# Normalisation scales by halves, and GpSimd as issuer of the maxima's rows in the second cross-attention

## The edit

The scales are made for 16 tiles at a time. Those of tiles 0 to 15 are made at the end of the stage before (for the self-attention all 32 in the setup), those of tiles 16 to 31 in the stage itself, in its step 2; the stage normalises its first tiles without waiting for either. VectorE's loop in the output projection is written out (`peel=NP`). In the second cross-attention GpSimd, not ScalarE, issues the transfers of the maxima's rows: the second half's of a pair in turn 3, the first half's in turn 7. The diff, cut (semaphore declarations are left out):

```diff
@@ -75,37 +75,43 @@
...
-        step(i * 2 + 1, 1, lambda n: True)
+    if peel < NP:
+        with eng.Fori(peel // 2, NP // 2) as i:
+            step(i * 2, 0, lambda n: True)
+            step(i * 2 + 1, 1, lambda n: True)
...
-def ln_scale_dve(dve, v, ln):
-
-
-    var = v["moments"][:, :, 1]
-    dve.tensor_scalar(v["vareps"][:], var, EPS, None, ALU.add).then_inc(ln["var_ready"], 1)
-    dve.wait_ge(ln["root_ready"], 1)
-    dve.reciprocal(v["rstd0"][:], v["root"][:]).then_inc(ln["chain"], 1)
-    dve.wait_ge(ln["chain"], 1)
-    dve.tensor_tensor(v["newton"][:], v["rstd0"][:], v["rstd0"][:], ALU.mult).then_inc(ln["chain"], 1)
...
+LN_OPS = 6
+HALF = B // 2
+
+
+def ln_var(dve, v, var_ready, b0, b1):
+    dve.tensor_scalar(v["vareps"][:, b0:b1], v["moments"][:, b0:b1, 1], EPS, None, ALU.add).then_inc(var_ready, 1)
+
+
+def ln_root(act, v, var_ready, count, root_ready, b0, b1):
+    act.wait_ge(var_ready, count)
+    act.activation(v["root"][:, b0:b1], v["vareps"][:, b0:b1], ACT.Sqrt).then_inc(root_ready, 1)
+
+
+def ln_scale(dve, v, root_ready, count, chain, b0, b1):
+
+
+    of = lambda name: v[name][:, b0:b1]
+    dve.wait_ge(root_ready, count)
+    dve.reciprocal(of("rstd0"), of("root")).then_inc(chain, 1)
+    dve.wait_ge(chain, 1)
+    dve.tensor_tensor(of("newton"), of("rstd0"), of("rstd0"), ALU.mult).then_inc(chain, 1)
+    dve.wait_ge(chain, 2)
+    dve.tensor_tensor(of("newton"), of("newton"), of("vareps"), ALU.mult).then_inc(chain, 1)
+    dve.wait_ge(chain, 3)
+    dve.tensor_scalar(of("newton"), of("newton"), -0.5, 1.5, ALU.mult, ALU.add).then_inc(chain, 1)
+    dve.wait_ge(chain, 4)
+    dve.tensor_tensor(of("rstd"), of("rstd0"), of("newton"), ALU.mult).then_inc(chain, 1)
+    dve.wait_ge(chain, 5)
+    dve.scalar_tensor_tensor(of("shift"), v["moments"][:, b0:b1, 0], -1.0, of("rstd"), ALU.mult, ALU.mult).then_inc(chain, 1)
...
@@ -222,6 +230,8 @@
             for b in range(B):
                 dve.wait_ge(stat_ready, b + 1)
                 dve.bn_aggr(v["moments"][:, b, :], stats[:, b, :]).then_inc(stat_ready, 1)
+            dve.wait_ge(stat_ready, 2 * B)
+            ln_var(dve, v, var_ready, 0, B)
             dve.wait_ge(row_loaded, 16)
             row = maskrow[:]
             dve.tensor_copy(maskpart[:, 0, :], row[:, 0, :]).then_inc(mask_chain, 1)
...
@@ -233,6 +243,7 @@
             dve.tensor_tensor(row[:, 2, :], row[:, 1, :], maskpart[:, 1, :], ALU.subtract).then_inc(mask_chain, 1)
             dve.wait_ge(mask_chain, 4)
             dve.tensor_copy(maskpart[:, 2, :], row[:, 2, :]).then_inc(mask_chain, 2)
+            ln_scale(dve, v, root_ready, 1, ln_chain, 0, B)
             dve.wait_ge(small_loaded, 16 * len(small))
 
             for name in ["L0_xattn_wq", "L1_xattn_Wq", "L1_xattn_bq"]:
...
@@ -527,6 +539,11 @@
                 pool.affine_select(out=seen, in_=seen, compare_op=ALU.is_ge, fill=0.0, base=0,
                                    pattern=[[0, G], [1, S]], channel_multiplier=-1).then_inc(kept, 1)
 
+            def send_max(n, b):
+                pool.wait_ge(front_emptied, filled(f"max{b}", n))
+                pool.dma_start(qs[MAXROW:MAXROW + 3, n % LANES, :, b * S:(b + 1) * S], mT[:, n % 2, b, :]).then_inc(
+                    m_rows[b][n % 2], 16)
+
             set_tables()
             for t in range(STEPS):
                 for u in range(8):
...
@@ -545,6 +562,10 @@
                             pool.tensor_tensor(heads, heads, placed, ALU.add).then_inc(x_mid, 1)
                             pool.wait_ge(x_mid, t + 1)
                         pool.tensor_tensor(xs, xs, bias, ALU.add).then_inc(x_pre, 1)
+                    if u == 3 and kind == "cross1" and has(t - 4):
+                        send_max(t - 4, 1)
+                    if u == 7 and kind == "cross1" and has(t - 3):
+                        send_max(t - 3, 0)
                     if u == 4 and has(t - 3):
                         split_max(t - 3, 0)
                     if u == 5 and has(t):
...
@@ -573,14 +594,15 @@
 
         @block.scalar
         def _(act):
-            ln_scale_act(act, v, ln)
+            if cross:
+                ln_root(act, v, var_ready, 1, root_ready, HALF, B)
 
             def copy_turned_max(n, b):
                 act.wait_ge(front_filled, filled(f"max{b}", n))
                 if has(n - 2):
                     act.wait_ge(m_rows[b][n % 2], 16 * (n // 2))
                 act.copy(mT[:, n % 2, b, :], frontb[0:3 * H, 0:S]).then_inc(front_emptied, 1)
-                if not own:
+                if masked:
                     act.wait_ge(front_emptied, filled(f"max{b}", n))
                     act.dma_start(qs[MAXROW:MAXROW + 3, n % LANES, :, b * S:(b + 1) * S], mT[:, n % 2, b, :]).then_inc(
                         m_rows[b][n % 2], 16)
...
@@ -635,6 +657,8 @@
                         act.activation(expT[:, j % 4, :], scoreB[j % 2][:], ACT.Exp).then_inc(exp_done, 1)
                     if u == 0 and has(t - 3):
                         copy_values(t - 3, 0)
+                    if u == 1 and cross and t == NP + 4:
+                        ln_root(act, v, var_ready, 2, root_ready, 0, HALF)
                     if u == 1 and has(t - 4):
                         copy_turned_max(t - 4, 1)
                     if u == 2 and own and has(t - 3):
...
@@ -683,7 +707,8 @@
 
         @block.vector
         def _(dve):
-            ln_scale_dve(dve, v, ln)
+            if cross:
+                ln_var(dve, v, var_ready, HALF, B)
 
             def natural(n, b):
                 i = 2 * n + b
...
@@ -753,6 +778,15 @@
                     if u == 1 and masked and has(t - 6):
                         dve.wait_ge(y_ready, t - 5)
                         update(t - 6, endb[:, W2:2 * W2].rearrange("p (b d) -> p b d", b=2))
+                    if u == 7 and cross and t == 2:
+                        ln_scale(dve, v, root_ready, 1, ln_chain, HALF, B)
+                    if u == 0 and cross and t == NP + 4:
+                        dve.wait_ge(upd, 5 * HALF // 2)
+                        ln_var(dve, v, var_ready, 0, HALF)
+                    if u == 4 and cross and t == NP + 4:
+                        ln_scale(dve, v, root_ready, 2, ln_next, 0, HALF)
+                    if u == 1 and cross and t == HALF // 2:
+                        dve.wait_ge(ln_chain, LN_OPS)
                     if u == 1 and has(t):
                         if has(t - 2):
                             dve.wait_ge(front_filled, filled("x", t - 2))
...
@@ -990,6 +1025,7 @@
                         act.activation(g[:, p, j:j + 1, :], v["o_all"][:, bass.ds(t, 1), j, :], ACT.Gelu,
                                        bias=v["L0_attn_bv"][:, j:j + 1]).then_inc(g_ready, 1)
             run_steps(act, step, 0)
+            ln_root(act, v, var_ready, 1, root_ready, 0, HALF)
             act.wait_ge(exp_ready, 1)
             act.copy(v["L0_ffn_W_exp"][:], expb[:])
 
...
@@ -1012,10 +1048,14 @@
         @block.vector
         def _(dve):
             def step(t, p, has):
+                if t == NP - 4:
+                    dve.wait_ge(upd, UPDATES * HALF // 2)
+                    ln_var(dve, v, var_ready, 0, HALF)
                 if has(t):
                     dve.wait_ge(y_ready, t + 1)
                     update_x(dve, v, t, yb[p][:, 0:W2].rearrange("p (b d) -> p b d", b=2), passed["dve"], upd)
-            run_steps(dve, step, 0)
+            run_steps(dve, step, 0, peel=NP)
+            ln_scale(dve, v, root_ready, 1, ln_next, 0, HALF)
 
 
 def split_product(pe, out, stationary, moving, start=True, stop=True):
...
@@ -1114,21 +1155,31 @@
                         act.activation(g[:, q, j, :], hidb[j // 2][:, (j % 2) * W2:(j % 2 + 1) * W2], ACT.Gelu,
                                        bias=v["L0_ffn_up_bias"][:, j:j + 1]).then_inc(g_ready, 1)
             run_steps(act, step, 1)
+            ln_root(act, v, var_ready, 2, root_ready, 0, HALF)
 
         @block.vector
         def _(dve):
-            ln_scale_dve(dve, v, ln)
...
+            ln_var(dve, v, var_ready, HALF, B)
 
             dve.memset(xn[:, :, :, D - 1:D], 1.0)
 
             def step(t, p, has):
+                if isinstance(t, int) and t == NP:
+                    dve.wait_ge(upd, UPDATES * HALF // 2)
+                    ln_var(dve, v, var_ready, 0, HALF)
+                if isinstance(t, int) and t == NP + 2:
+                    ln_scale(dve, v, root_ready, 2, ln_next, 0, HALF)
                 if has(t):
                     wait(dve, xT_ready, t - 1)
+                    if not isinstance(t, int):
+                        dve.wait_ge(ln_chain, LN_OPS)
                     for b in range(2):
                         n = t * 2 + b
                         dve.tensor_scalar(xn[:, p, b:b + 1, 0:D - 1], v["x"][:, bass.ds(n, 1), 0:D - 1],
                                           v["rstd"][:, bass.ds(n, 1)], v["shift"][:, bass.ds(n, 1)],
                                           ALU.mult, ALU.add).then_inc(ln_done, 1)
```

(35 more changed lines are left out.)

## What the kernel has to compute

```python
x = x + _L0_attn_ref(_layernorm(x, axis=-1), ...)      # causal, 16 heads, gelu and projection
x = x + _L0_xattn_ref(_layernorm(x, axis=-1), ctx_1024, mask_Bx1xSxS2_ff0, ...)
x = x + _L0_ffn_ref(_layernorm(x, axis=-1), ...)       # butterfly weights, gelu
x = x + _L1_attn_ref(_layernorm(x, axis=-1), ...)      # causal, rotary positions
x = x + _L1_xattn_ref(_layernorm(x, axis=-1), ctx_1024, mask_Bx1x1xS2_ff0, ...)
x = x + _L1_ffn_ref(_layernorm(x, axis=-1), ...)       # shared expert and 8 routed experts, top 2
```

```python
scores = jnp.einsum('bhqd,bhkd->bhqk', q, k) * scale + attention_mask
probs = jax.nn.softmax(scores, axis=-1)
ctx = jnp.einsum('bhqk,bhkd->bhqd', probs, v)
```

## The kernel as it stood

| what | before |
| --- | --- |
| median time of 3 runs | 1617.99 us (1616.47 to 1618.22) |
| profiled execution, own time | 1618.91 us |
| its span in the profile | 1617.0 us |
| TensorE busy | 1372.8 us (85%) |
| VectorE busy | 1144.4 us (71%) |
| ScalarE busy | 802.1 us (50%) |
| GpSimd busy | 754.3 us (47%) |
| mean DMA rate | 60 GB/s |

### One profiled run, no edit

How to read it: one execution, slowest core, us unless ns; L and a number is a source line. 1 busy time by engine, 2 the same in 40 slices (tenths; PEclk the granted TensorE clock), 3 DMA queues, 4 the chain that set the end, 5 groups by cost and what they waited for, 6 DMA issues and landing times. The chain is left out here.

```text
span 1617.0 us, 44099 instructions
## 1 busy us (share of the span) xinstructions
PE 1372.8 (85%) x15720; PEld 1097.5 (68%) x15720; DVE 1144.4 (71%) x4141; ACT 802.1 (50%) x1969; POOL 754.3 (47%) x1091
## 2 busy tenths in 40 slices
PE   1699999848999997879999999999754887868998
PEld 0477767726676666757887778777533666658898
DVE  5677776478898755568778877787445666657877
ACT  1455555624555554425555565565522666543332
POOL 3877775055444321147666766666336544230000
PEclk9999999958999998989999999999975999868999
DMA  4433331045555330000000000000004444200000
GB/s 125 116 94 92 100 91 37 1 137 174 180 159 159 105 102 1 18 22 2 2 2 2 2 2 2 2 2 2 1 20 133 132 132 127 61 1 8 14 16 16
DMA packets 80627, 96.75 MB, mean 60 GB/s; under 512 B 11374, under 2 KB 71086, under 8 KB 75058
## 3 DMA queue, kind: packets, MB, share of 16 engines
q1 hardware_dynamic: 74978, 92.10, 19.4%
q10 hardware_dynamic: 5456, 2.12, 0.5%
HBM read 71.68 MB, written 21.00 MB: 57 GB/s over the span
## 5 line engine op out<-in xcount | busy, mean ns | idle before, releaser
L1253 POOL TENSOR_TENSOR rot_qk<-rot_turns 128x512 f32<-128x512 f32 x128 | 164.0, 1281 | 160.7 <-DVE rot_turns L1374 157.6
L635 ACT ACTIVATE cross_expT<-cross_scoreB 128x512 f32<-128x512 f32 x256 | 150.2, 600 | 104.6 <-PE cross_scoreB L820 91.8
L1291 ACT COPY rot_pT<-rot_turn 128x512 f32<-128x512 f32 x128 | 82.1, 641 | 161.9 <-PE rot_out L1452 157.0
L751 DVE CUSTOM_DVE_ANT_0 self_seen<-self_scoreA,v_causal 128x128 bf16<-128x128 f32 x512 | 113.5, 282 | 68.8 <-PE self_scoreA L820 68.8
L1244 POOL TENSOR_TENSOR rot_probs<-rot_probs,rot_inv 128x512 f32<-128x512 f32 x128 | 133.1, 1042 | 24.4 <-DVE rot_inv L1337 22.2
L1271 ACT ACTIVATE rot_probs<-rot_score,rot_negmax 128x128 f32<-128x128 f32 x512 | 142.6, 437 | 0.0
L751 DVE CUSTOM_DVE_ANT_0 cross_seen<-cross_scoreA,cross_mask_q 128x128 bf16<-128x128 f32 x512 | 117.4, 286 | 33.3 <-PE cross_scoreA L820 33.2
L744 DVE TENSOR_REDUCE cross_negmax<-cross_scoreA 128x4 f32<-128x512 f32 x128 | 87.3, 688 | 71.2 <-PE cross_scoreA L820 69.1
L1374 DVE TENSOR_TENSOR rot_turns<-rot_proj,v_rope_cos 128x512 f32<-128x512 f32 x128 | 87.8, 686 | 55.4 <-PE rot_proj L1026 55.3
L820 PE MATMUL cross_scoreA<-cross_ks,cross_qs 125*128 125x128 bf16 x1024 | 106.3, 230 | 21.3 <-DMA cross_ks<-mask_scratch 8.4
L820 PE MATMUL cross_scoreB<-cross_qs,cross_ks 128*128 128x128 bf16 x1024 | 105.7, 228 | 17.1 <-DMA cross_qs<-cross_mT 16.1
(11 more groups left out here) (301 smaller groups left out, 3999.0 us busy)
## 6 DMA issues: line engine op xcount, KB each, us to landing
stack_scratch<-cross_part SPq DMA_DIRECT2D x32, 384.0 KB, 2.6
cross_qs<-stack_scratch SPq DMA_DIRECT2D x64, 192.0 KB
cross_ks<-stack_scratch SPq DMA_DIRECT2D x64, 192.0 KB
stack_scratch<-self_part SPq DMA_DIRECT2D x16, 384.0 KB
self_qs<-stack_scratch SPq DMA_DIRECT2D x32, 192.0 KB
self_ks<-stack_scratch SPq DMA_DIRECT2D x32, 192.0 KB
v_w_up<-in_L_ffn_up_weights SPq DMA_DIRECT2D x9, 512.0 KB, 6.5
v_w_down<-in_L_ffn_down_weights SPq DMA_DIRECT2D x9, 512.0 KB, 7.3
```

The lines of the kernel that those rows point to most:

```text
L635: act.activation(expT[:, j % 4, :], scoreB[j % 2][:], ACT.Exp).then_inc(exp_done, 1)
L751: dve.tensor_tensor_reduce(seen[:, (8 * k + u) % 3, i, :], scoreA[u % 2][:, i * S:(i + 1) * S], hidden, -1.0, 3e38, ALU.add, ALU.min, to[: ...
L1253: pool.tensor_tensor(qk[:, n % 2, u % 2, u // 2], turns[:, i % 2, 0], turns[:, i % 2, 1, ::-1, :], ALU.add).then_inc(rotated, 1)
L1291: act.copy(pT[:, un % 2, :], turnb[:]).then_inc(pT_ready, 1)
```

## Expected

In-order TensorE, waiting for maxima's rows issued behind GpSimd's split, was to set the second cross-attention's pace: 26 us slower, less 12 us from normalisation, about 14 us slower, 1632 us; range 1610 to 1645 us.

## Timing with the edit

Slower: a run takes 1.3% more time than it did.

The kernel became slower: 1640.26 us (1637.07 to 1642.86, 4 runs) beside 1618.11 us (1616.47 to 1618.27), ratio 1.0134 with a 95% interval of 1.0115 to 1.0152. That is 22 us. The profiled execution has a span of 1640.2 us beside 1617.0 us.

What follows compares the result with a forecast made beforehand.

Steps and rivals of the forecast that it cites:

- The sum of the parts: Whole kernel: 26 us slower from the maxima's rows and 12 us faster from the normalisation, together about 14 us slower.
- The delay returns in every step: Second cross-attention: GpSimd's split hangs on TensorE's product of turn 4, so the late rows delay every step.
- The step of 12.9 us: Second cross-attention: the step of 10.88 us grows to about 12.9 us, rows landing near 1339.2, wanted at 1336.65.
- the 24 us of idle time: Second cross-attention: the longer step, over 12 steps, makes the kernel 24 us slower.
- The transfer's time of 3.3 us from issue to use: Turn 7: GpSimd's transfer takes the same 3.3 us as ScalarE's, which released TensorE 3.34 us after its issue began.
- About 4 us more in the first step, 2 us less in the last ones: Second cross-attention: GpSimd's clearing of keys adds about 4 us at first; last steps, without a split, win about 2 us.
- 12 us from the scales: Normalisation at all stage changes: about 15 us won, tails' losses and the output projection's gain counted, net 12 us faster.
- The starts: Stage starts: some 2.8 us less in feed-forward and rotary, similar in self-attention and experts, about 1.8 per cross-attention; about 15.
- The tails: Ends of four stages: Sqrt table load before the last copies and VectorE's chain before the last update cost roughly 1 us each.
- The written-out loop of VectorE: Output projection: VectorE's unrolled loop should win 1 or 2 us.
- The gain on ScalarE: Second cross-attention: ScalarE loses an issue of 0.73 us per transfer; TensorE's 1.06 us wait for the copy behind it shrinks.

## Afterwards

### Why the prediction was right, and where its terms were off

**Direction and main mechanism: right.** The forecast was 1632 us in a range of 1610 to 1645 us, with 0.65 for slower; 1640.26 us was measured, 22 us slower than before where 14 was forecast. The main cause of the slowdown is GpSimd's place for the transfer of the first half's maxima: in its program the issue stands behind the last operation of its split of queries and keys, so it comes 2.05 us after the rows are ready, and TensorE, which takes its work in order, waits 3.05 us for it in the step read closely. Putting only that transfer on GpSimd gave the whole loss (1639.05 us); putting only the other one there gave none (1611.27 us); with both back on ScalarE it was 1611.4 us; moving the issue ahead of two of the split's three operations won back 16 us (1624.16 us).

**The sum of the parts: near, and partly by luck.** The forecast was 26 us slower for the maxima's rows and 12 us faster for the scales. The medians give 28 us (23 to 33) and 6 us (2 to 10). The two traces, one execution each, give about 33 us and 10 us. The 26 us came near because the step's term was too large in idle time and left out the clock, as told below.

**The delay returns in every step: right.** The forecast's reason was that the split waits for a product of turn 4, so a TensorE that is held up does not find the rows any earlier next time. In each of 11 steps TensorE waited 2.2 to 3.5 us for the first half's rows; its whole wait for the rows grew from 9.7 to 37.2 us.

**The step of 12.9 us: too short, and wrongly composed.** The mean step was 11.8 us before (130 us for 11 steps; the row I took, 10.88 us, was one of the short ones) and 14.5 us after (160 us), 2.7 us more instead of the forecast 2.05. I put all of the delay as idle time and the slower clock at nothing. The runs showed 1.4 us of idle time in a step (15.7 of the 30.0 us over 11 steps) and 1.3 us of slower products (14.3 us): the same products at a mean granted clock of 0.86 instead of 0.95. Behind the eleven waits for the first half's rows, 2.2 to 3.5 us each, the granted clock averaged 0.50 to 0.73 over the next 3.9 us. Idle time grew by less than the wait for the rows, since the wait of 11.3 us for ScalarE's copy went at the same time. Had I only added the clock's 14.3 us to the 24 us of idle time, the stage's forecast would have been too high.

**The transfer's time of 3.3 us from issue to use, taken from ScalarE's: right.** GpSimd's transfer released TensorE 3.14 us after its issue began (1339.18 to 1342.32), ScalarE's 3.34 us. In the kernel with the earlier issue it was 2.17 us. The Trainium skill, "DMA: Bandwidth & Descriptors", Specifications, gives a first byte after about 1 us for a transfer issued by GpSimd and about 0.6 us for one of ScalarE; no pair of rows here isolates that difference of 0.4 us.

**About 4 us more in the first step, 2 us less in the last ones: near, both a little smaller.** In the first step the transfer also stands behind GpSimd's clearing of keys, and TensorE's first wait for these rows was 8.9 us instead of 3.9 us. In the stage's length about 2.8 us of that is seen: up to the copy that opens the eleven steps (53.02 us after the stage's start before, 53.51 us after) 0.5 us more, though TensorE's first product came 2.3 us sooner. From the copy that closes them to the stage's end it was 0.8 us less (50.24 and 49.46 us).

**12 us from the scales: too much.** With both transfers back on ScalarE the kernel was 6 us faster than before (2 to 10 us by the interval). The starts came as forecast: in the feed-forward stage the first tile is normalised 2.95 us sooner. The tails took a little less than I had put: the last update waited for VectorE's chain 0.7 us in the feed-forward and 0.7 us in the rotary stage, and the last copy of the second cross-attention waited 0.9 us behind the table load. By the traces some 2 us are missing, and they lie in two places. The written-out loop of VectorE in the output projection should have won 1 or 2 us; its last update came only 0.35 us sooner within the stage (38.02 instead of 38.37 us after the table load), and with the chain of the scales behind it the stage became 0.7 us longer. And in the first cross-attention the head start of 2.3 us was gone by the sixth pair (60.84 us after the stage's start, 61.12 us before the change): one wait of 2.7 us for the maxima's rows stands there that was not there before. Why that transfer came later is not settled; no run here isolates it. The rest of the difference, between the 10 us of the traces and the 6 us of the medians, is within the spread of single executions (1602.68 to 1617.85 us for the kernel with both transfers on ScalarE).

**The gain on ScalarE: there, and without worth.** Its copy of the output follows the cast at once, and TensorE's wait of 11.3 us for it over 11 steps left the head of the list of waits. TensorE only came sooner to the rows, for which it then waited longer. With ScalarE issuing the first half's rows again the copy's wait was there again (14.3 us over the stage) and the kernel was faster, 1611.27 us.

### What to carry to other kernels

Before a transfer is moved to an engine that seems idle, read what stands ahead of it in that engine's own order at that moment: the same queue was free of charge in one turn and cost 28 us in another. Moving the transfer ahead of that work is not free either, for the work then comes later: here TensorE's wait for the split of the maxima grew by 5.1 us over 11 steps. When a stall of some microseconds is added to each step of TensorE, price the slower clock behind it too; here it was about as dear as the idle time. And a head start at a stage's beginning counts only if the stage is not set later by something that does not move with it.

### What the runs showed of the hardware

A transfer of 12 KB issued by GpSimd held that engine for 0.64 us, ScalarE's issue held ScalarE for 0.73 us. From GpSimd's issue to the product that waited for it 2.9 to 3.5 us passed in eleven steps, and 2.17 us in the step shown of the kernel with the earlier issue; from ScalarE's, 3.34 and 3.96 us in two steps. A VectorE operation on 16 values per partition took 3.50 us when it began just behind a GpSimd memset of 3.52 us, though the same operation takes 0.17 us in the feed-forward stage, and the normalisation of a 128x128 tile that began 0.08 us behind it took 3.48 us too.

In the kernel with the earlier issue most waits for the rows were between 0.9 and 2.5 us, one in a step, and the mean granted clock over 11 steps was still 0.90 instead of 0.95; I had expected most of the clock's fall to go once the wait was about 1 us, and five of the eleven waits were over 2 us.
